# Unread TensorE products in two waiting passages, VectorE alone summing the first batch's tokens, and one normalisation moved

## The diff under test

`keep_busy(bank, count)` is a new helper that issues `count` 128x128 products of the identity with itself into a PSUM bank; nobody reads them. Fourteen are put into the passage from B to C and nineteen into the one from C to D. In the first batch of stage C the sum of the tokens is now added by VectorE in both halves, and GpSimd's share of it is gone (the later batches keep the split). ScalarE normalises the eighth tile of the first batch ahead of the last square of stage C instead of behind it.

```diff
--- before.py
+++ after.py
@@ -941,6 +941,11 @@
                 pe.wait_ge(wide_ready, batch + 1)
                 pe.transpose(ps_c, wide[:].rearrange("b e r -> b (e r)"), ident[:1, :1]).then_inc(turned, 1)
 
+            def keep_busy(bank, count):
+
+                for _ in range(count):
+                    pe.matmul(ps[:, bank, 0:P], ident[:], ident[:], start=True, stop=True)
+
 
             pe.wait_ge(consts, 3 + P // 32)
             spread_blocks(0)
@@ -1023,9 +1028,12 @@
                 if turn == EARLY:
                     mix_in(0)
                     spread_rstd1(EARLY - 1)
+                    pe.wait_ge(h_evacuated, TILES // 2 - 1)
+                    keep_busy(7, 10)
                     turn_y(B_END - 1)
                     variance1(EARLY)
                     variance2(0)
+                    keep_busy(7, 4)
                     project_pair(TILES // 2 - 1)
                     continue
                 turn_of(order, turn)
@@ -1043,10 +1051,15 @@
             read_out(TPB)
             spread_rstd1(LAST_END - 2)
             spread_rstd1(LAST_END - 1)
+            pe.wait_ge(z1_ready, LAST_END - 2)
+            keep_busy(S1, 5)
             reduce_total(0)
+            keep_busy(S1, 3)
             router_logits(0)
+            keep_busy(S1, 8)
             router_turn(0)
             read_out(TPB + 1)
+            keep_busy(S1, 3)
 
 
 
@@ -1354,9 +1367,9 @@
                     act.activation(wout_hi[:], wout[:], ACT.Identity).then_inc(wout_hi_ready, 1)
             square1(LAST_END - 2)
             normalise_c(TPB - 2)
+            normalise_c(TPB - 1)
             square1(LAST_END - 1)
             silu_x(LAST_END - 3)
-            normalise_c(TPB - 1)
             split_x(B_END)
             silu_x(LAST_END - 2)
             router_exp(0)
@@ -1981,6 +1994,7 @@
                 turn_of(order_end, turn)
                 for c in first_tiles(turn - 2):
                     add_up(c, 0)
+                    add_up(c, 1)
                 if turn == EARLY + 5:
                     bias_sum()
                     scale_wout()
@@ -1989,6 +2003,7 @@
             take_var1(LAST_END - 2)
             take_var1(LAST_END - 1)
             add_up(TPB - 2, 0)
+            add_up(TPB - 2, 1)
             scale1(LAST_END - 3)
             add_up(TPB - 1, 0)
             add_up(TPB - 1, 1)
@@ -2188,11 +2203,8 @@
                 turn_of(order[3:], turn)
                 for c in first_tiles(turn - 1)[1:]:
                     root_c(c)
-                for c in first_tiles(turn - 2):
-                    add_up(c)
             root1(LAST_END - 2)
             root1(LAST_END - 1)
-            add_up(TPB - 2)
             root_c(TPB)
```

## The program it belongs to

```python
x = L0_attn_data                                   # (4, 1024, 1024) f32
x = layernorm(x + x @ (W0 * block_mask).T)         # stage A
x = layernorm(x + x @ W1.T + b1 + lora(x))         # stage B, adapter chosen per batch
h = x @ Win.T + bin                                # stage C, width 128
for layer in range(4):
    h = h + sconv(silu(ln1(h))) * scl
    h = h + silu(ln2(h) @ W1.T + b1) @ W2.T + b2
x = layernorm(x + lnl(h) @ Wout.T + bout)
q = x[:, 179:-1].mean(axis=1)                      # stage D: the router wants the sum of the tokens
routing = softmax(q @ router_W.T + router_b)       # per batch, 8 experts
x = layernorm(x + x @ W.T + b + 2 * sum_e routing_e * (x @ A_e.T) @ B_e.T)
```

## The kernel as it stood

| what | value |
|---|---|
| measured, median of 3 | 1703.55 us (1703.47 to 1708.78) |
| the profiled execution's own time | 1703.37 us |
| its span in the profile | 1701.6 us |
| PE (TensorE) busy | 1655.2 us, 97% of the span |
| DVE (VectorE) busy | 1049.7 us, 62% |
| ACT (ScalarE) busy | 648.1 us, 38% |
| POOL (GpSimd) busy | 441.5 us, 26% |
| the chain that ended last | PE 90%, DVE 4%, issue 2%, ACT 2%, DMA 1% |
| mean granted TensorE clock | 0.985 of full |

### Its profile

How to read it: one execution, slowest core, us unless ns; L and a number is a source line. 1 busy time by engine, 2 the same in 40 slices (tenths; PEclk the granted TensorE clock), 3 DMA queues, 4 the chain that set the end, 5 groups by cost and what they waited for, 6 DMA issues and landing times.

```text
span 1701.6 us, 22743 instructions
## 1 busy us (share of the span) xinstructions
PE 1655.2 (97%) x8002; PEld 1337.5 (79%) x8002; DVE 1049.7 (62%) x1993; ACT 648.1 (38%) x937; POOL 441.5 (26%) x377
## 2 busy tenths in 40 slices
PE   6999999999999999999989999999899999999998
PEld 5788888888888888888866676666578788888886
DVE  6433453436555555566777777777767776776633
ACT  2434333333333333322344455555433333433311
POOL 4111111100000000000276777773323222222200
PEclk9999999999999999999989999999699999999999
DMA  7324233333332333341140000002356465555321
GB/s 273 112 100 146 96 118 124 124 112 124 106 115 102 115 116 115 110 147 72 50 170 25 1 1 1 1 1 103 135 195 210 155 207 209 188 184 187 135 87 50
DMA packets 72690, 196.57 MB, mean 116 GB/s; under 512 B 8835, under 2 KB 17027, under 8 KB 72323
## 3 DMA queue, kind: packets, MB, share of 16 engines
q1 hardware_dynamic: 51842, 125.92, 21.9%
q10 hardware_dynamic: 20736, 69.22, 10.2%
HBM read 122.75 MB, written 72.35 MB: 115 GB/s over the span
## 4 chain that ended last, share of the span: by engine, by line
PE 90%; DVE 4%; issue 2%; ACT 2%; DMA 1%; POOL 0%; ACTq 0%; POOLq 0%; DVEq 0%; SPq 0%
PE ps L689 20%; PE ps L691 20%; PE ps L690 20%; PE ps L896 7%; PE ps L838 3%; PE ps L703 3%; PE ps L796 2%; PE ps L886 2%; PE ps L844 2%; PE ps L888 2%; PE ps L887 2%; PE ps L864 1%; PE ps L808 1%; PE ps L810 1%; PE ps L809 1%
## 5 line engine op out<-in xcount | busy, mean ns | idle before, releaser
L689 PE MATMUL ps<-wall_x,x_hi 128*128 128x512 f32 x1008 | 400.3, 397 | 8.9 <-DVE wall_x L1430 3.7
L691 PE MATMUL ps<-wall_x,x_lo 128*128 128x512 f32 x1008 | 395.0, 392 | 0.0
L690 PE MATMUL ps<-wall_x,x_hi 128*128 128x512 f32 x1008 | 394.6, 391 | 0.0
L2083 POOL TENSOR_TENSOR rstd<-var_eps,minus_half 128x1 f32<-128x1 f32 x96 | 77.1, 803 | 886.6 <-DVE minus_mean L1465 886.6
L1456 DVE BATCH_NORM_STATS2 stats<-row 128x6 f32<-128x512 f32 x192 | 133.0, 694 | 174.5 <-ACT row L1114 170.1
L689 PEld LDWEIGHTS ps<-wall_x,x_hi 128*128 128x128 f32 x1008 | 190.4, 189 | 51.5 <-issue 7.4
L691 PEld LDWEIGHTS ps<-wall_x,x_lo 128*128 128x128 f32 x1008 | 190.2, 189 | 40.3
L690 PEld LDWEIGHTS ps<-wall_x,x_hi 128*128 128x128 f32 x1008 | 190.6, 189 | 37.5
L689 PE MATMUL ps<-wall_y,x_hi 128*128 128x512 f32 x512 | 202.6, 396 | 0.0
L691 PE MATMUL ps<-wall_y,x_lo 128*128 128x512 f32 x512 | 199.8, 390 | 0.0
L690 PE MATMUL ps<-wall_y,x_hi 128*128 128x512 f32 x512 | 199.7, 390 | 0.0
(11 more groups left out here) (262 smaller groups left out, 2823.2 us busy)
## 6 DMA issues: line engine op xcount, KB each, us to landing
x_scratch<-row ACTq DMA_DIRECT2D x64, 512.0 KB, 2.7
x_in<-x_scratch SPq DMA_DIRECT2D x64, 512.0 KB, 3.7
w_first<-in_w_t SPq DMA_DIRECT2D x64, 256.0 KB, 3.0
out<-row ACTq DMA_DIRECT2D x32, 512.0 KB, 2.6
x_in<-in_x_t SPq DMA_DIRECT2D x29, 512.0 KB, 3.4
cx<-x_scratch SPq DMA_DIRECT2D x24, 512.0 KB, 4.1
x_scratch<-cx ACTq DMA_DIRECT2D x24, 512.0 KB, 3.6
w_in<-in_w_t SPq DMA_DIRECT2D x32, 256.0 KB, 3.0
```

The lines of the kernel that those rows point to most:

```text
L689: pe.matmul(bank, hi[:, k], wall[:, k, 0, cols], start=(k == 0), stop=False)
L690: pe.matmul(bank, hi[:, k], wall[:, k, 1, cols], start=False, stop=False)
L691: return pe.matmul(bank, lo[:, k], wall[:, k, 0, cols], start=False, stop=(k == KC - 1))
L2083: pool.tensor_tensor(rstd[:, i:i + 1], var_eps[:, i:i + 1], minus_half[:, 0:1], ALU.pow)\
```

## Timing with the edit

New time over old: 0.9958, so close to no change.

The changed kernel takes 1696.07 us (median; 1695.51 to 1698.66) against 1703.74 us before, a ratio of 0.9958 with a 95% interval of 0.9946 to 0.997: 7.7 us, or 0.4%, faster. The profiled execution took 1696.03 us. The mean granted clock rose from 0.985 to 0.994 between the two profiled executions.

The account below looks back on a forecast made before the run. TensorE was taken to set the time almost everywhere, so only two passages where it waits or runs at half clock count. The sum was 1703.5 - 3 - 4 = 1696.5 us, range 1689.5 to 1702.

Parts of the forecast that it names:

- 4 us from the second: Passage from C to D: VectorE's adds, the eighth tile sooner and an earlier full clock together gain 4 us.
- First passage, 3 us forecast: Passage from B to C: unread products fill two TensorE waits, keep the clock full, bring projection and variances sooner; 2 to 4 us.
- The length of the products: First passage: ten unread products take about 1.4 us, four about 0.6 us, fitting inside the waits and delaying nothing.
- VectorE's adds, 0.7 us for each pair of tiles: Second passage: four adds alone take 2.8 us, so VectorE gains 0.7 us per pair and GpSimd is free for the roots.
- The eighth tile sooner, 2 us forecast: Second passage: ScalarE can normalise it some 5 us sooner, so the reduction of the total waits less; counted as 2 us.
- The clock behind the reduction, 2 to 3 us less what the waits take back: Second passage, 20 us behind: fillers bring the clock back earlier, 2 to 3 us, less what next waits on VectorE take back.
- The way to slower: Fillers fail to hold the clock, delay the reduction at half speed, and the clock drops elsewhere: about 1707 us; slower 0.06.

## Afterwards

### Why the prediction was right in sum, and which of its steps missed

The prediction said 1696.5 us, 3 us from the first passage and 4 us from the second. The change brought 7.7 us (1703.74 to 1696.07 us, ratio 0.9958, interval 0.9946 to 0.997). **The main cause is TensorE's granted clock**, which is less often at half (1.2 GHz) in the two passages: from 1190 to 1240 us it rose from 0.73 to 0.93, from 850 to 900 us from 0.86 to 0.93, and its mean over the whole from 0.986 to 0.993. The kernel before shows the same link among its own runs: those at 0.989 took 1701.1 to 1701.9 us, those at 0.984 1702.9 to 1704.6 us. A smaller part is shorter waits for VectorE and ScalarE.

No single part of the change does it. Taken back one at a time from the changed kernel, the products of the first passage cost 3.1 us (1699.13 us), VectorE's adds 3.4 us (1699.52 us), the products of the second passage 2.3 us (1698.33 us) and the moved normalisation 2.0 us (1698.11 us). These sum to 10.8 us, more than the 7.7 us of the whole. What was measured alone gave less than its share: all the products together took the kernel before to 1700.02 us, 3.5 us less and not 5.4 us, and the adds alone measured 0.9992 (0.9981 to 1.0002), six runs near 1700 us and four near 1705 us. The profiles of all ten kernels add up better: on average 2.0 us in the first passage, 2.6 to 4.2 us in the last turn of stage C and 1.4 us from there to stage D.

**First passage, 3 us forecast: the size held, one part of the mechanism only at times.** The step was that the products fit inside two waits and keep the clock at full, so that the projection comes sooner, and that later dips stay. In the pair of profiles the clock from 860 to 865 us went from 0.50 to 1.00, the projection started 1.42 us sooner, the dip around 871 us stayed, and leaving these products out cost 3.1 us. In three of the five profiled kernels with these products the clock still fell to 0.66 to 0.73 there, and the passage was as short: the sooner start held in all five, the full clock in two. The pair of traces alone shows only 0.8 us, because the profiled execution of the kernel before happened to lose little there: profiles without these products need 27.5 to 29.7 us for the passage, profiles with them 26.6 to 26.9 us.

**The length of the products: too small.** Ten were estimated at 1.4 us and four at 0.6 us, from eight transposes of 1.10 us; they took 2.40 and 1.14 us, as each f32 product left two records of about 0.12 us. They still fitted into the waits of 2.94 and 1.43 us.

**VectorE's adds, 0.7 us for each pair of tiles: right in mechanism, a term missing.** Four adds alone take 2.49 us where two beside GpSimd's took 3.48 us, so the direct gain is 1.0 us. The Trainium skill says the same of such a pair ("SBUF — State Buffer", section "Who interferes with whom"): a VectorE instruction with two SBUF inputs contends with a GpSimd instruction that reads SBUF. The trace agrees: an add takes 0.62 us in the changed kernel with GpSimd idle and 1.7 us before beside GpSimd's adds. What the sum left out is what TensorE's shorter wait did to the clock. In the last turn of stage C TensorE waited 1.75 us for VectorE before, the clock was at half behind that wait, and four products took 3.76 us. With a wait of 0.85 us the clock stayed at full, and they took 1.96 us. The stretch around it shrank from 12.81 to 8.64 us in the profiles. It was 8.6 us in all six profiled kernels with VectorE alone and 11.2 us (twice) or 12.8 us in the three with GpSimd adding and no product in that wait. Filling that wait with seven unread products in the kernel before gave 9.51 us, so 3.3 of the 4.2 us between the two profiles are the clock and 0.9 us the adds. Against the two profiles of 11.2 us the clock is 1.7 us of 2.6 us.

**The eighth tile sooner, 2 us forecast: the median agrees, the reason does not, and the trace shows only 0.5 us.** The step was that the reduction of the total, which waited for that tile, would start sooner. The reduction no longer waits for the total, but TensorE now waits 2.94 us (0.78 us before) for the last square, which stands behind the normalisation on ScalarE. With the tile normalised last, the reduction started 10.05 us behind the first transpose of stage D, against 11.15 us in the changed kernel. The move trades a wait in front of the reduction for one in front of a sum of squares. With the tile normalised last the clock had fallen by the router, and the eight products there took 3.78 us instead of 2.05 us and delayed the router's turn themselves (7.69 us after the reduction's start, not 5.26 us). But VectorE took the router's result up at once there and 1.2 us late in the changed kernel, so that from the first transpose to the first product of stage D the two differ by 0.5 us (24.03 and 23.55 us). Without any unread product the move changed the start of the reduction by 0.02 us. That the forecast of 2 us agrees with the medians (1698.11 and 1696.07 us) is luck as far as the traces show; where the other 1.5 us arise is open.

**The clock behind the reduction, 2 to 3 us less what the waits take back: right.** Without the second passage's products the clock was at half from 1205 to 1225 us, the reduction took 3.41 us instead of 1.84 us, and the kernel 2.3 us more. The loss varies: over all profiles this stretch needs 23.6 to 26.7 us without such products and 23.4 to 24.0 us with them.

**The way to slower did not come, but its parts are real.** Products at half clock did delay the router's turn in the kernel with the tile normalised last. And a local gain can be missing from the whole: with one wait filled in the kernel before, the stretch was 3.3 us shorter in the profile and the median stayed (1703.27 us, 0.9996, 0.9985 to 1.0006). Where its runs lost the 3.3 us again is open: only one of them was profiled, it was the slowest of the ten (1705.55 us), and it lost 5.9 us in four other stretches of unchanged code, 2.2 us of it in the first passage. The same holds for the split between the parts. The granted clock varies from run to run of one program, so the 2.0 to 3.4 us of each part are differences of medians with intervals about 0.1% wide on either side, and their order is not settled.

### What to carry to other kernels

Where a tuned kernel has TensorE at half clock, look in the timeline for the waits ahead of each stretch at half and price the whole stretch, not the wait: here 0.9 us less wait was worth 2.6 to 4.2 us locally. Unread products helped where they fitted the wait and nothing urgent stood behind them, so count them at the half clock; shortening the wait by relieving the engine that TensorE waits for works as well. Take all such waits of a passage together, since one fixed alone left the median as it was here, and judge by medians of several runs, since one pair of traces gave 0.8 us for a part that was worth 3.1 us by the medians. And follow a delay to where it is taken up: products at half clock held the router's turn back by over 1 us, and most of it was gone by the first product of stage D.

### What the runs showed of the hardware

- An unread 128x128 f32 product of the identity leaves two records and takes 0.24 us at full clock (2.40 us for ten) and up to 0.47 us at half (3.78 us for eight).
- Behind waits of 1.73, 1.74 and 1.75 us in the last turn of stage C the clock fell before the four 128x512 products behind were through (3.60, 3.49 and 3.76 us), and behind waits of 0.84 to 0.86 us in the same place it stayed at full in all six profiles that have them (1.96 us). Behind the first three the rest of the stretch took 7.48, 7.48 and 9.07 us, against 5.8 us at full clock: the same wait can cost twice as much in one execution as in another.
- The falls of one program land differently from run to run: the kernel with adds and move but no products took 1698.04 to 1702.6 us at clocks of 0.989 down to 0.986. The Trainium skill ("TensorE: Matmul & The Clock Gate", section "What's actually happening") has the activity judged on a cycle that runs free and does not reset when the kernel starts; the spread here agrees with that, but no run here shows the cycle.
- VectorE and GpSimd also met differently behind the first passage: with everything sooner, one split took 1.58 us (0.69 us before) and one scan 2.30 us (1.28 us before), and VectorE's sum for the next squares came later behind them. In the changed kernel a GpSimd multiplication that had begun first ran beside each of the two. Before, none ran beside the split, and one began behind the start of the scan and took 2.20 us itself, against 1.73 us: which of the two engines loses time went with which began first. So the 1.42 us won at the projection had shrunk to 0.76 us at the next sums of squares (871.80 us before, 871.04 us after).
